# Attention's score chain spread over two more steps, with its scores, values and node sums held in other places

### What is the reference?

```python
x = _layernorm(x + _L0_gnn_ref(x, edge_index, edge_type_16, ...), axis=-1)
x = _layernorm(x + _L1_gnn_ref(x, src, dst, edge_type_32, ...), axis=-1)
x = _layernorm(x + _L2_gnn_ref(x, edge_index, ...), axis=-1)
x = _layernorm(x + _L3_gnn_ref(x, ..., src, dst), axis=-1)   # row = src, col = dst below
...
def _L3_gnn_ref(h, Wq, bq, Wk, bk, Wv, bv, row, col):
    q = (h @ Wq + bq).reshape(n, OUT_DIM, H) * scaling
    k = (h @ Wk + bk).reshape(n, OUT_DIM, H)
    v = (h @ Wv + bv).reshape(n, OUT_DIM, H)
    s = jnp.einsum('edh,edh->eh', q[row], k[col])
    m = jax.ops.segment_max(s, row, num_segments=n)
    p = jnp.exp(s - m[row])
    z = jax.ops.segment_sum(p, row, num_segments=n)
    attn = p / z[row]
    out = jax.ops.segment_sum(attn[:, None, :] * v[col], row, num_segments=n)
```

### Which lines change?

The scores, once transposed, are copied by ScalarE from PSUM to SBUF (two buffers), and all scans and the subtraction read them there; the second pair of scans writes a buffer of its own (FS). The maxima across chunks of a batch move one step later, its value products to the third step after its products (from the first and second), its adds to the fourth. The value products read the weights from their SBUF copy and not from PSUM. The four node sums of a batch go into one PSUM bank, and an add waits for all four. The queries run further ahead. Walks have three more steps at the end. In the diff, ordering bodies show only the new order.

```diff
-POST_AT = [math.ceil(r / 4) + 1 for r in READY4]
+POST_AT = [math.ceil(r / 4) + 4 for r in READY4]
...
+    FS = sb("FS", [P, 2, P])
+    sT = XH[:, NT + CB + 4 + OR:NT + CB + 6 + OR]
...
-    M = sb("M", [P, 2, P])
+    M = sb("M", [P, 3, P])
...
-    X_COL, X_DIF, X_OUT = 256, 258, 128
+    X_COL, X_DIF, X_OUT = 256, 4 * 2 * WA, 128
...
-    STEPS = range(-1, KB + 3)
-    DVE_STEPS = range(-2, KB + 3)
+    STEPS = range(-2, KB + 6)
...
 
         def difference(k):
             pe.wait_ge(s_m, k + 1)
-            pe.matmul(p_sm[:, X_DIF:X_DIF + 1], con[:, C_SL:C_SL + P], M[:, (k - 1) % 2, P - 1:P], start=True,
+            if k >= 2:
+                pe.wait_ge(s_add, 4 * (k - 1))
+            pe.matmul(p_w[:, k % 2, X_DIF:X_DIF + 1], con[:, C_SL:C_SL + P], M[:, (k - 1) % 3, P - 1:P], start=True,
                       stop=False)
-            pe.matmul(p_sm[:, X_DIF:X_DIF + 1], con[:, C_SF:C_SF + P], M[:, k % 2, 0:1], start=False,
-                      stop=True).then_inc(s_df, 1)
+            pe.matmul(p_w[:, k % 2, X_DIF:X_DIF + 1], con[:, C_SF:C_SF + P], M[:, k % 3, 0:1], start=False, stop=True)
 
         def weights_back(k):
             pe.wait_ge(s_ex, k + 1)
             if k > 0:
                 pe.wait_ge(s_ps, k)
-                pe.wait_ge(s_pv, 4 * k)
             pe.transpose(p_bk[:, 0:P], pT[:], ident).then_inc(s_bk, 1)
 
         def window_sums(q):
             k, j = q // 4, q % 4
             pe.wait_ge(s_pv, q + 1)
             pe.wait_ge(s_oh1, q + 1)
-            if q >= 2:
-                pe.wait_ge(s_add, q - 1)
+            if k >= 2:
+                pe.wait_ge(s_add, 4 * (k - 1))
+            at = j * 2 * WA
             for c in range(QC):
-                pe.matmul(p_w[:, q % 2, 0:WA], PV[:, q % VRING, c, :], oh1[:, k % OH1, j * QC + c, :], start=(c == 0),
-                          stop=(c == QC - 1))
+                pe.matmul(p_w[:, k % 2, at:at + WA], PV[:, q % VRING, c, :], oh1[:, k % OH1, j * QC + c, :],
+                          start=(c == 0), stop=(c == QC - 1))
             for c in range(QC):
-                last = pe.matmul(p_w[0:HEADS, q % 2, WA:2 * WA], ps[:, k % 2, j * QC + c, :],
+                last = pe.matmul(p_w[0:HEADS, k % 2, at + WA:at + 2 * WA], ps[:, k % 2, j * QC + c, :],
                                  oh1[:, k % OH1, j * QC + c, :], start=(c == 0), stop=(c == QC - 1))
             last.then_inc(s_mm, 1)
 
         def scores_t(k):
             pe.wait_ge(s_sc, k + 1)
+            if k > 0:
+                pe.wait_ge(s_sTc, k)
             pe.transpose(p_sT[:, 0:P], SC[:, k * CB:(k + 1) * CB, :].rearrange("p c h -> p (c h)"),
                          ident).then_inc(s_sT, 1)
 
         def output_t(t):
             nodes = slice(t * P, (t + 1) * P)
-            pe.wait_ge(s_add, 4 * (POST_AT[t] - 1))
-            pe.wait_ge(s_d, min(POST_AT[t], KB))
+            pe.wait_ge(s_add, 4 * (POST_AT[t] - 4))
+            pe.wait_ge(s_sTc, min(POST_AT[t], KB))
             if t > 0:
                 pe.wait_ge(s_ot, t)
             pe.transpose(p_sT[:, X_OUT:X_OUT + P], agg[:, 0, nodes], ident)
...
 
         def body():
             for k in STEPS:
...
+                if batch(k - 4):
+                    window_sums(4 * k - 13)
+                if 0 <= 4 * k + 2 < NQ:
+                    queries(4 * k + 2)
+                if batch(k - 1):
                     scores_t(k - 1)
...
+                if batch(k - 2):
+                    columns(k - 2)
+                if 0 <= 4 * k + 3 < NQ:
+                    queries(4 * k + 3)
+                if batch(k - 3):
+                    if k > 3:
+                        difference(k - 3)
+                    window_sums(4 * k - 12)
+                if 0 <= 4 * k + 4 < NQ:
+                    queries(4 * k + 4)
+                if batch(k - 1):
                     rows(k - 1)
...
+                if batch(k - 3):
+                    window_sums(4 * k - 11)
                 for t in in_step(k):
                     output_t(t)
+                if 0 <= 4 * k + 5 < NQ:
+                    queries(4 * k + 5)
+                if batch(k - 3):
+                    window_sums(4 * k - 10)
+                if batch(k - 2):
+                    weights_back(k - 2)
         passes(pe, ns, turn, body)
 
     def scalar(act):
...
             here = oht[:, q % QRING, :]
             act.activation(here, here, ACT.Relu, bias=one_col, scale=-1.0).then_inc(s_hot, 1)
 
+        def scores_copy(k):
+            act.wait_ge(s_sT, k + 1)
+            if k >= 2:
+                act.wait_ge(s_d, k - 1)
+            act.activation(sT[:, k % 2, :], p_sT[:, 0:P], ACT.Copy).then_inc(s_sTc, 1)
+
         def rows_copy(k):
             act.wait_ge(s_rows, k + 1)
             act.activation(R0[0:1, 0, :, 1:CB + 1], p_sm[0:1, 0:P].rearrange("p (c h) -> p h c", h=HEADS), ACT.Copy)
...
         def body():
             act.wait_ge(s_near, 2)
             for k in STEPS:
...
+                if batch(k - 3):
+                    weights_copy(k - 3)
+                if 0 <= 4 * k + 6 < NQ:
+                    far(4 * k + 6)
+                    hot(4 * k + 6)
                 if k == 0:
                     act.activation(agg[:], agg[:], ACT.Copy, scale=cur[:, 2:3]).then_inc(s_keep, 1)
...
+                if batch(k - 2):
+                    rows_ordered(k - 2)
+                if batch(k - 1):
+                    scores_copy(k - 1)
+                if batch(k - 2):
+                    columns_copy(k - 2)
+                if 0 <= 4 * k + 7 < NQ:
+                    far(4 * k + 7)
+                    hot(4 * k + 7)
+                for t in in_step(k - 1):
+                    deviation(t)
+                if batch(k - 4) and k > 4:
+                    fade(k - 4)
+                if 0 <= 4 * k + 8 < NQ:
+                    far(4 * k + 8)
+                    hot(4 * k + 8)
+                if batch(k - 1):
                     penalties(k - 1)
                     rows_copy(k - 1)
...
+                if batch(k - 2):
+                    weights(k - 2)
+                if 0 <= 4 * k + 9 < NQ:
+                    far(4 * k + 9)
+                    hot(4 * k + 9)
         passes(act, ns, turn, body)
 
     def vector(dve, turn_sums):
...
             here = SC[:, k * CB:(k + 1) * CB, :]
             dve.tensor_tensor(here, here, hs[:], ALU.add).then_inc(s_sc, 1)
 
-        def scans(k, start, end):
-            s = p_sT[:, 0:P]
-            dve.tensor_tensor_scan(FB[:, 0, :], pen[:, k, 0:P], s, start, ALU.add, ALU.max)
-            return dve.tensor_tensor_scan(FB[:, 1, ::-1], pen[:, k, 1:P + 1][:, ::-1], s[:, ::-1], end, ALU.add,
+        def scans(k, into, start, end):
+            s = sT[:, k % 2, :]
+            dve.tensor_tensor_scan(into[:, 0, :], pen[:, k, 0:P], s, start, ALU.add, ALU.max)
+            return dve.tensor_tensor_scan(into[:, 1, ::-1], pen[:, k, 1:P + 1][:, ::-1], s[:, ::-1], end, ALU.add,
                                           ALU.max)
 
         def chunk_max(k):
-            dve.wait_ge(s_sT, k + 1)
-            scans(k, LOW, LOW).then_inc(s_fb, 1)
+            dve.wait_ge(s_sTc, k + 1)
+            scans(k, FB, LOW, LOW).then_inc(s_fb, 1)
 
         def row_max(k):
             dve.wait_ge(s_r0, k + 1)
...
 
         def segment_max(k):
             dve.wait_ge(s_ic, k + 1)
-            scans(k, ic[:, 0:1], ic[:, 1:2]).then_inc(s_fb2, 1)
+            scans(k, FS, ic[:, 0:1], ic[:, 1:2]).then_inc(s_fb2, 1)
             dve.wait_ge(s_fb2, k + 1)
-            dve.tensor_tensor(M[:, k % 2, :], FB[:, 0, :], FB[:, 1, :], ALU.max).then_inc(s_m, 1)
+            dve.tensor_tensor(M[:, k % 3, :], FS[:, 0, :], FS[:, 1, :], ALU.max).then_inc(s_m, 1)
             dve.wait_ge(s_m, k + 1)
-            dve.tensor_tensor(Dt[:], p_sT[:, 0:P], M[:, k % 2, :], ALU.subtract).then_inc(s_d, 1)
+            dve.tensor_tensor(Dt[:], sT[:, k % 2, :], M[:, k % 3, :], ALU.subtract).then_inc(s_d, 1)
 
         def fade_log(k):
-            dve.wait_ge(s_df, k)
-            dve.tensor_scalar(al[:, 0:1], p_sm[:, X_DIF:X_DIF + 1], 0.0, cont[:, k:k + 1], ALU.min,
+            dve.wait_ge(s_mm, 4 * k + 4)
+            dve.tensor_scalar(al[:, 0:1], p_w[:, k % 2, X_DIF:X_DIF + 1], 0.0, cont[:, k:k + 1], ALU.min,
                               ALU.mult).then_inc(s_a1, 1)
 
         def values(q):
...
                 dve.wait_ge(s_mm, q - VRING + 1)
             dve.tensor_tensor(PV[:, q % VRING].rearrange("p c (d h) -> p c d h", h=HEADS),
                               G[:, slot:slot + QC, D:2 * D].rearrange("p c (d h) -> p c d h", h=HEADS),
-                              bc(p_bk[:, j * QC * HEADS:(j + 1) * QC * HEADS].rearrange("p (c h) -> p c h", h=HEADS), 2, HD),
+                              bc(ps[:, k % 2, j * QC:(j + 1) * QC, :], 2, HD),
                               ALU.mult).then_inc(s_pv, 1)
 
         def rescale(k):
...
                 dve.wait_ge(s_add, q)
             else:
                 dve.wait_ge(s_keep, 1)
```

(77 more changed lines are left out.)

### Where does the old version spend its time?

How to read it: one execution, slowest core, us unless ns; L and a number is a source line. 1 busy time by engine, 2 the same in 40 slices (tenths; PEclk the granted TensorE clock), 3 DMA queues, 4 the chain that set the end, 5 groups by cost and what they waited for, 6 DMA issues and landing times.

```text
span 2057.0 us, 36111 instructions
## 1 busy us (share of the span) xinstructions
PE 1611.9 (78%) x10160; PEld 1326.8 (65%) x10160; DVE 1503.5 (73%) x4761; ACT 1127.2 (55%) x2223; POOL 1449.6 (70%) x1482
## 2 busy tenths in 40 slices
PE   3977878888599898898399999997628767776776
PEld 2766766767478777787387877773417656665665
DVE  7876666666578788687377777775859878787875
ACT  2355646555578677676466655551565454555542
POOL 7777777777477777776677777771277777777771
PEclk9756565555589999899699999998955555555555
DMA  6232232323133343433524343432286555656551
GB/s 181 57 86 81 63 88 55 89 55 88 44 101 101 100 109 94 131 102 88 149 75 132 109 132 108 132 97 86 80 220 174 159 166 154 172 151 170 154 143 32
DMA packets 171436, 231.76 MB, mean 113 GB/s; under 512 B 48220, under 2 KB 123983, under 8 KB 170980
## 3 DMA queue, kind: packets, MB, share of 16 engines
q0 software_dynamic: 53376, 123.02, 22.4%
q1 hardware_dynamic: 116710, 104.76, 17.0%
q10 hardware_dynamic: 1154, 1.67, 0.3%
HBM read 196.52 MB, written 36.08 MB: 113 GB/s over the span
## 4 chain that ended last, share of the span: by engine, by line
POOL 16%; PE 16%; DVE 8%; issue 8%; DMA 5%; ACT 3%; SPq 1%; DVEq 0%; POOLq 0%; ACTq 0%
POOL G L1950 12%; POOL G L728 5%; PE p_d L847 3%; PE p_d L918 3%; PE p_g L905 3%; PE p_g L795 2%; DMA G<-kv_d,idx 2%; DMA G<-h_d,idx 2%; PE p_w L2005 1%; PE p_o L828 1%; DVE hs L2203 1%; DVE XH L2197 1%; DVE PV L2256 1%; SPq L676 1%; ACT agg L1176 1%
## 5 line engine op out<-in xcount | busy, mean ns | idle before, releaser
L728 POOL DMA_INDIRECT G<-h_d,idx x624 | 626.7, 1004 | 226.9 <-issue 178.9
L1950 POOL DMA_INDIRECT G<-kv_d,idx x416 | 404.7, 973 | 162.0 <-issue 157.4
L728 POOL DMA_INDIRECT G<-in_x,idx x416 | 403.9, 971 | 131.3 <-issue 110.0
L795 PEld LDWEIGHTS p_g<-S,G 128*128 128x128 f32 x2080 | 354.4, 233 | 186.8 <-issue 113.9
L795 PE MATMUL p_g<-S,G 128*128 128x96 f32 (+1 forms) x2080 | 376.6, 315 | 117.7 <-DMA G<-in_x,idx 67.6
L1364 DVE SCALAR_TENSOR_TENSOR S<-con,rel,shared 128x96 f32<-128x96 f32 (+1 forms) x1040 | 262.2, 294 | 0.6 <-issue 0.3
L1143 ACT ACTIVATE work<-con,lo_f 128x128 bf16<-128x128 f32 x416 | 143.2, 392 | 203.2 <-PE p_d L807 202.8
L1391 DVE TENSOR_TENSOR agg<-agg,p_g 128x96 f32 (+1 forms) x520 | 120.1, 231 | 178.8 <-PE p_g L795 160.5
L1482 DVE TENSOR_TENSOR work<-work,p_d 128x312 f32 (+1 forms) x416 | 181.0, 465 | 83.9 <-PE p_d L807 77.6
L918 PE MATMUL p_d<-Sb,kv_s 128*128 128x288 f32 x728 | 221.5, 422 | 19.1 <-ACT kv_s L1135 15.5
L2005 PE MATMUL p_w<-oh,PV 128*128 128x40 f32 x832 | 195.1, 410 | 22.0 <-DVE PV L2256 21.0
(11 more groups left out here) (315 smaller groups left out, 2995.1 us busy)
## 6 DMA issues: line engine op xcount, KB each, us to landing
dst_b<-in_dst_row SPq DMA_DIRECT2D x104, 240.0 KB, 3.4
work<-A_d SPq DMA_DIRECT2D x25, 800.0 KB, 6.5
A_d<-work SPq DMA_DIRECT2D x12, 1600.0 KB
G<-h_d,idx POOLq DMA_INDIRECT x624
G<-in_x,idx POOLq DMA_INDIRECT x416
kv_s<-low_d SPq DMA_DIRECT2D x52, 128.0 KB
G<-kv_d,idx POOLq DMA_INDIRECT x416
kv_s<-low_d SPq DMA_DIRECT2D x52, 96.0 KB
```

The source lines that it names most:

```text
L728: pool.indirect_dma_start(G[:, n % GRING, :], None, l.table, bass.IndirectOffsetOnAxis(ap=l.places[:, c:c + 1], axis=0)).then_inc(s_arr[i ...
L795: last = pe.matmul(p_g[:, g % PB, 0:width], G[:, c % GRING, :], S[:, c % (SRING * GR), 0:width], start=(k == 0), stop=(k == GR - 1))
L1950: pool.indirect_dma_start(G[:, c % KRING, :], None, d["kv"], bass.IndirectOffsetOnAxis(ap=idx[:, c:c + 1], axis=0)).then_inc(s_arr[c // QC ...
```

### What were the times without the change?

| | before |
|---|---|
| profiled execution: time, span | 2058.76 us, 2057.0 us |
| PE, PEld, DVE, ACT, POOL busy over the span | 78%, 65%, 73%, 55%, 70% |
| granted TensorE clock, 1550 to 2057 us (share of full speed) | 0.50 |
| first and last start of a gather in attention | 1485.3 and 2015.5 us |
| its shortest, median and longest instruction | 942, 946 and 1956 ns |
| means of the four scans of a batch that read the scores | 410, 394, 469, 454 ns |
| DVE busy from 1800 to 1900 us | 78.37 us of 100 |
| PE busy in the same stretch | 71.03 us |
| POOL busy in the same stretch | 76.31 us |

### Faster or slower?

New time over old: 1.0127, so slower.

The changed kernel takes 2088.57 us (median of 7 runs, 2083.60 to 2093.38) against 2062.64 us for the kernel before (median of 8 runs, 2057.89 to 2064.87). The ratio is 1.0127, with a 95% interval of 1.0109 to 1.0144: the change costs 1.3%, about 26 us.

A forecast was written before the change was run, and what follows sets the result against it. The prediction took GpSimd's row gather as the limit where the change acts; 2058.5 us plus 50 us of gather holds plus 15 us of tail was stated as about 2120 us, then predicted as 2115 us, range 2068 to 2145.

The forecast's parts named there:

- 50 us of held gathers: In the gather phase: value products and scans with two SBUF inputs hold gathers 1.5 to 2.5 us more per batch, 26 batches.
- 15 us of tail: After the last gather: five more quads of window sums, 12.5 us, plus some 3 us of chain waits; agg sums end later.
- Gathers set the middle of the stage: Mid-stage: gathers run 1.25 us apart while VectorE waits, so taking waits out of the scores' chain shortens nothing.
- one unbroken piece of 2.3 us: On VectorE: chunk maxima, a value product and the one-hots directly behind each other, about 2.3 us, lengthening the gathers' hold.
- five more quads at 2.49 us: After the last gather: window sums of quads 91 to 103 remain instead of 96 to 103, adding 12.5 us.
- some 3 us of waits: In the tail after the last gather: chain waits that no queries hide add some 3 us.
- Outputs behind them are unchanged: At the stage's end: outputs behind the agg sums take as long as before, adding nothing.

### Why the forecast of slower was right and its terms were not

The forecast was 2115 us: 2058.5 us with 50 us of held gathers and 15 us of tail added, which makes 2123.5 and not the 2120 that it states, and then shaded. The kernel takes 2088.57 us, 26 us more than the kernel before. The main cause is the tail behind the last product, 21 us longer; held gathers add 7.4 us. The direction and both mechanisms held. Both sizes were off, and they missed to opposite sides.

**Gathers set the middle of the stage, so a shorter chain saves nothing: right.** With the change the gathers still follow each other at their own pace. With half of them left out (one execution each) the old order ran a batch in 17.0 us and the new one in 17.3, with VectorE 94% busy in the old one: even then the spread chain had no wait worth removing.

**Value products with both inputs in SBUF hold gathers: right, and mis-sized.** The forecast gave the hold 50 us; it measured 7.4 us, from 531.1 to 538.5 us between first and last gather. Of the changed kernel's phase 10.4 us go when the value products alone read PSUM again (528.1 us). The step that failed is the count of one unbroken piece of 2.3 us (scans, value product, one-hots) behind which a gather would wait. In the trace a gather is held to the end of the scan, the value product or the one-hots that run when it begins; what follows a scan or a product doesn't take the hold over. Short pieces meet few gathers for a short time each: value products held 28 of the 416 gathers, by 9.2 us in all and 0.53 us at most, scans 18 by 2.7 us, and the one-hots, now apart, hold 4.3 us instead of 9.1. The order decides the rest: with the SBUF operand put into the kernel before, where a value product follows the one-hots, one gather was held 1.73 us and the phase grew by 22.4 us.

The Trainium skill ("SBUF — State Buffer", section "SBUF: two separate sides") says that a VectorE operation with two SBUF inputs takes a port pair shared with GpSimd for its whole length, against GpSimd operations that read SBUF. The trace agrees for the products: 1.48 instead of 0.95 us beside one from SBUF, 0.95 beside one from PSUM. It agrees for the scans too: 1.15 us beside one from SBUF, 0.95 beside one from PSUM. The hold of 1.73 us over an add that reads PSUM is longer than that sentence alone would give.

**A longer tail by lag: right in kind, 21 us instead of 15. This is the main cause.** Last product to last window sum took 23.4 us in all three kernels with the old order, whatever their gathers did, and 40.6 us in four with the new order and whole sums. The lag of value products, sums and adds behind the products is work that remains when no gather hides it: thirteen quads of sums instead of seven. The forecast counted five more quads at 2.49 us and some 3 us of waits. The trace has six more, and a step of four takes TensorE 11.5 us, since transposes and other small matmuls stand between its sums: six quads are one and a half steps, 17.3 us by this estimate, and 17.2 were measured. Waits don't explain it, for TensorE is busy for 38.5 of the 40.6 us, and its work there grew by 18.2 us.

TensorE isn't the only limit close by. Cutting the six additional quads' sums took 9.7 us of work off TensorE and shortened the tail by 2.7 us only; cutting all thirteen left 30.8 us. Behind TensorE's sums lies a round between VectorE and ScalarE, 10.5 us in its first step against TensorE's 11.5, later 7 us. ScalarE's table loads matter little: with whole sums the tail was 40.6 us with or without them, and with the six sums cut taking them away gave 1.1 us. They do stand in the path when all sums are cut, and how long that path is without them wasn't measured. No run put the old lag back while keeping the rest of the change, so the 17.2 us are tied to it by the count of sums and by TensorE's busy time.

**"Outputs behind them are unchanged": wrong, by 3.7 us.** Last sum to last normalisation went from 5.28 to 8.99 us. Of this 1.3 us are the fade factor, the rescale of the earlier sums by it and the adds of a batch, which now start after its last sum; 2.4 us are a third node tile that is turned and normalised behind them, where it was two. This is read from the traces; no run tried it alone.

Not settled: why a hold passes from one-hots over an add to a value product, but not from a value product to a scan or to one-hots; and how much of the tail a drain order of its own could take out, which wasn't tried.

### What carries over to other kernels?

In a pipeline paced by one engine (here 416 gathers, 1.25 us apart), more lag between stages bought nothing in the middle and was paid in full at the end: count the steps that are added behind the last item and multiply by the longest round of any engine there, all its small work included (1.5 steps of 11.5 us here). Cutting one engine's share may only uncover the next one's. Before moving a VectorE operand from PSUM to SBUF, look at what GpSimd does beside it: one such operand cost 10 us in an order where it stands ahead of the one-hots and 22 us where it follows them.

### What did the runs show of the hardware?

A gather's issue instruction beside VectorE work is held by what runs about 0.1 us after it began, and until that ends: it took 1.48 us with a value product from SBUF, 1.96 us with four one-hot comparisons (1.01 us) just begun, 0.95 us beside products with one input in PSUM. Elementwise instructions back to back can pass the hold on, even over one with a PSUM input (2.68 us in all), while scans of two SBUF inputs behind a product didn't. ScalarE's table loads (1.28 us each, two per step) in the tail could be removed without any effect while the window sums were whole.
